# 22 pairs of score blocks beside the experts, and the experts' chain spread over more steps of the conv attention

### What does this kernel compute?

```python
# conv attention, 1024 positions, 8 heads of 16, then two wide heads of 64
scores = einsum('bhqd,bhkd->bhqk', qh, kh) / sqrt(hd)
standard_out = einsum('bhqk,bhkd->bhqd', softmax(scores), vh)
...
fused = silu(combined @ ff_w1.T + ff_b1) @ ff_w2.T + ff_b2
x = group_norm(fused @ out_w.T + out_b) + residual
# token attention, 1024 tokens, 8 heads of 16
t = t + attn(layer_norm(t))
# experts: top 2 of 8
h = gelu(einsum('td,edh->teh', layer_norm(t), w1) + b1)
t = t + einsum('ted,te->td', einsum('teh,ehd->ted', h, w2) + b2, gate_output)
```

### What does the change do?

The token attention takes 44 blocks early instead of 48: the two pairs in the scores' banks are gone, and the first four token steps take 5 blocks each. The first scores of the token attention wait for the experts' banks instead of for the pairs; its first weighing waits for the pairs. The transposed rows of groups 4 and 5 and the first turn of maxima stand between pairs (behind pairs 0, 7 and 16); the pair behind each of them uses the banks `MX` again instead of those that hold the small product. In the conv attention the norm, its transposes, logits, routes, slots and gates stand some steps later, the blocks per step are dealt out anew, and the layer norm's second half takes two blocks' maxima before it waits for the reciprocal root.

```diff
@@ -78,20 +78,20 @@
 ALL_BLOCKS = HEAD_BLOCKS + MULTI * NT * 2
 UNIT = HEAD_BLOCKS // 4
 A_FRONT = 64
-B_EARLY = 48
+B_EARLY = 44
 FAMILIES = {"a0": (0, 0, A_FRONT, 0), "a1": (0, A_FRONT, ALL_BLOCKS, 1), "b": (1, 0, HEAD_BLOCKS, 0)}
 
 
 START_WINDOW = {0: ["pre"], 1: ["norm"]}
-CONV_WINDOW = {0: ["turn_a1_1"], 1: ["tro0"], 2: ["tro1"], 3: ["tro2"], 4: ["tro3"], 7: ["trn0"], 8: ["trn1"],
-               9: ["logits"], 10: ["tra0"], 12: ["turn_a1_2"], 13: ["slots"], 15: ["km0"], 16: ["km1"], 17: ["qm0"],
-               18: ["qm1"], 19: ["tra1"], 20: ["turn_a1_3"], 21: ["trg0"], 22: ["trg1"], 23: ["b20"], 24: ["b21"],
-               26: ["tra2"], 28: ["turn_a1_4"]}
-
-CONV_EXTRA = {5: ["stats_e"], 6: ["norm_e"], 11: ["routes"], 17: ["gates"]}
+CONV_WINDOW = {0: ["turn_a1_1"], 1: ["tro0"], 2: ["tro1"], 3: ["tro2"], 4: ["tro3"], 8: ["tra0"], 9: ["trn0"],
+               10: ["trn1"], 11: ["turn_a1_2"], 12: ["km0"], 13: ["logits"], 15: ["km1"], 16: ["slots"], 18: ["qm0"],
+               19: ["qm1"], 20: ["turn_a1_3"], 22: ["tra1"], 23: ["trg0"], 24: ["trg1"], 25: ["b20"], 26: ["b21"],
+               27: ["tra2"], 28: ["turn_a1_4"]}
+
+CONV_EXTRA = {5: ["stats_e"], 7: ["norm_e"], 15: ["routes"], 21: ["gates"]}
 PARTS_WINDOW = {2: ["tra3"], 4: ["tob0"], 6: ["tob1"], 12: ["tg0"], 14: ["tg1"]}
-EXPERT_WINDOW = {1: ["ff1"], 2: ["ff2"], 3: ["outp"], 4: ["tg2", "post"], 7: ["tr_x"], 8: ["tg3"], 10: ["tr_nb"],
-                 11: ["kB"], 12: ["tg4", "qB"], 13: ["vB"], 17: ["tg5"], 25: ["turn_b_0"]}
+EXPERT_WINDOW = {1: ["ff1"], 2: ["ff2"], 3: ["outp"], 4: ["post"], 5: ["tg2"], 7: ["tr_x"], 8: ["tg3"], 10: ["tr_nb"],
+                 11: ["kB"], 12: ["qB"], 13: ["vB"], 14: ["tg4"], 17: ["tg5"], 25: ["turn_b_0"]}
 TOKEN_WINDOW = {1: ["pre"], 4: ["turn_b_1"], 5: ["norm"], 8: ["kA0"], 9: ["kA1"], 10: ["qA0"], 11: ["qA1"],
                 12: ["turn_b_2"], 13: ["vA0"], 14: ["vA1"], 15: ["c10"], 16: ["c11"], 17: ["vm0"], 18: ["vm1"],
                 19: ["turn_b_3"], 20: ["res0"], 21: ["res1"], 22: ["c20"], 23: ["c21"], 25: ["c30"], 26: ["turn_a0_0"],
@@ -99,20 +99,20 @@
 TOKEN_EXTRA = {0: ["start_pre"], 3: ["start_x1"], 7: ["start_xh"]}
 
 
-CONV_BLOCKS = (4, 3, 3, 3, 3, 0, 1, 5, 5, 4, 0, 1) + (6, 4, 3, 2, 3, 4, 5, 5) + (4,) * 8 + (0,) * 4
-TOKEN_BLOCKS = (5, 4, 4, 3) + (4,) * 8 + (5, 5, 5, 5, 4, 4, 4) + (5, 5, 5, 5, 6, 6) + (5, 5, 5, 6, 6, 5) + (0,)
+CONV_BLOCKS = (4, 3, 3, 3, 3, 1, 3, 2, 4, 4, 2) + (4, 3, 4, 2, 3, 5, 5, 4, 2) + (4,) * 8 + (0,) * 4
+TOKEN_BLOCKS = (5, 5, 5, 5) + (4,) * 8 + (5, 5, 5, 5, 4, 4, 4) + (5, 5, 5, 5, 6, 6) + (5, 5, 5, 6, 6, 5) + (0,)
 
 HALVES = {"ff2": ("ff_act", "ff2_half"), "outp": ("ff2", "outp_half"), "tr_x": ("xr", "trx_half"),
           "tr_nb": ("ln_b", "trn_half"), "kB": ("xh_b", "kb_half"), "qB": ("xh_b", "qb_half")}
 PAIR_SLOT = 14
 SLOT_PAIRS = 2
 TURN_PAIR = UNIT // 2
-ROWS_PAIR = 6
+BETWEEN_PAIRS = {0: "tg4", 7: "tg5", TURN_PAIR: "turn_b_0"}
 LAST_NORM = ("tro", "trn", "logits", "slots", "trg", "b2")
 LAST_TILES = {0: ["tg0", "tg1"], 5: ["tg2"], 9: ["tg3"], 13: ["tg4"], 17: ["tg5"]}
 LAST_RESULT = {0: ["res0", "res1"]}
 SLOTS = TILES + 2
-UNDER_EXPERTS = SLOT_PAIRS * (SLOTS - PAIR_SLOT)
+assert SLOT_PAIRS * (SLOTS - PAIR_SLOT) == B_EARLY // 2
 
 
 def turns_of(counts, blocks):
@@ -367,10 +367,8 @@
 
         def early_banks(d):
 
-            if d < UNDER_EXPERTS:
-                return pair() if d % 2 else ps[:, MX:MX + 2, :]
-            at = (SC, SC + 2, MX)[(d - UNDER_EXPERTS) % 3]
-            return ps[:, at:at + 2, :]
+            turned = sum(at < d for at in BETWEEN_PAIRS)
+            return pair() if (d + turned) % 2 else ps[:, MX:MX + 2, :]
 
 
         with nc.Block() as block:
@@ -726,18 +724,11 @@
                     pe.wait_ge(done["k_even"], 1)
                     pe.wait_ge(done["q1_b"], 2)
                     pe.wait_ge(blocks_used["a1"], ALL_BLOCKS - A_FRONT)
-                if d == 1:
-                    pe.wait_ge(small_free, small["vB"])
-                if d == UNDER_EXPERTS:
-                    pe.wait_ge(gelu_done, NC * TILES)
-                elif d == UNDER_EXPERTS + 1:
-                    pe.wait_ge(y_used, GROUPS)
-                elif d >= UNDER_EXPERTS + 2:
-                    pe.wait_ge(blocks_used["b"], 2 * (d - 2))
-                elif d >= 2:
-                    pe.wait_ge(blocks_used["b"], 2 * (d - 1))
-                if d in (ROWS_PAIR + 1, TURN_PAIR + 1):
-                    pe.wait_ge(small_free, small["turn_b_0" if d == TURN_PAIR + 1 else "tg5"])
+                before = d - 1 if d - 1 in BETWEEN_PAIRS else d - 2
+                if before >= 0:
+                    pe.wait_ge(blocks_used["b"], 2 * (before + 1))
+                if d - 2 in BETWEEN_PAIRS:
+                    pe.wait_ge(small_free, small[BETWEEN_PAIRS[d - 2]])
                 for i in range(2):
                     rows = slice(32 * (h + i), 32 * (h + i + 1))
                     pe.matmul(early_banks(d)[:, i, :], parts[rows, 1, 0, tile * P:(tile + 1) * P],
@@ -874,7 +865,8 @@
                     pe.wait_ge(exp_done[a], 2 * (n - 1) + pr + 1)
                 elif a == 1:
 
-                    pe.wait_ge(blocks_used["b"], B_EARLY)
+                    pe.wait_ge(gelu_done, NC * TILES)
+                    pe.wait_ge(y_used, GROUPS)
                 for j in range(2):
                     h = 2 * pr + j
                     mm = pe.matmul(ps[:, SC + h, :], ks[:, slot_of(a, g), h, t * P:(t + 1) * P],
@@ -891,6 +883,7 @@
                     pe.wait_ge(last_taken, 1)
                 if a == 1 and n == 0:
                     pe.wait_ge(small_free, small["vB"])
+                    pe.wait_ge(blocks_used["b"], B_EARLY)
                 for j in range(GH):
                     c = VW * (2 * j + g)
                     mm = pe.matmul(ps[32 * j:32 * j + 32, OB, :], va[a][:, t, c:c + 2 * HD], prob[:, n % 3, j, :],
@@ -1006,19 +999,15 @@
                         expert_out(s - 2)
                     if conv:
                         for name in small.expert.get(s, ()):
-                            if name != "tg5":
+                            if name not in BETWEEN_PAIRS.values() or not token:
                                 small_product(name)
                     if token and s >= PAIR_SLOT:
                         for i in range(SLOT_PAIRS):
                             d = SLOT_PAIRS * (s - PAIR_SLOT) + i
-                            if d < UNDER_EXPERTS:
-                                early_pair(d)
-                            if d in (ROWS_PAIR, TURN_PAIR):
+                            early_pair(d)
+                            if d in BETWEEN_PAIRS:
                                 pe.wait_ge(blocks_used["b"], 2 * d)
-                                small_product("turn_b_0" if d == TURN_PAIR else "tg5")
-                if token:
-                    for d in range(UNDER_EXPERTS, B_EARLY // 2):
-                        early_pair(d)
+                                small_product(BETWEEN_PAIRS[d])
                 if not token:
                     for name in small.token.get(0, ()):
                         small_product(name)
@@ -1159,7 +1148,7 @@
                         exps(0, n)
                     for name in small.conv.get(n, ()):
                         small_product(name)
-                    if n == 12:
+                    if n == 17:
                         act.wait_ge(done["gate_diff"], 1)
                         act.activation(ex[:, :, :], logit[:, :, :], ACT.Exp).then_inc(done["gate_exp"], 1)
             if conv:
@@ -1303,6 +1292,8 @@
                                   ).then_inc(done[f"ln_var_{name}"], 1)
 
             def layer_norm(src, name):
+                reduce_next()
+                reduce_next()
                 dve.wait_ge(done[f"ln_rstd_{name}"], 1)
                 link(dve.scalar_tensor_tensor(out=nb[:, :], in0=mv[:, :, 0], scalar=-1.0, in1=rs[:, :],
                                               op0=ALU.mult, op1=ALU.mult))
@@ -1669,13 +1660,9 @@
                         if s >= PAIR_SLOT:
                             for i in range(SLOT_PAIRS):
                                 d = SLOT_PAIRS * (s - PAIR_SLOT) + i
-                                if d < UNDER_EXPERTS:
-                                    reduce_pair(d)
+                                reduce_pair(d)
                                 if d == TURN_PAIR:
                                     small_product("turn_b_0")
-                if token:
-                    for d in range(UNDER_EXPERTS, B_EARLY // 2):
-                        reduce_pair(d)
             if front and not token:
                 start_pre()
                 small_product("pre")
```

### What does the profiler show before the change?

The page is one execution under the profiler, slowest core; times in us unless marked ns, Lnnn a source line. Parts: engine busy times, 40 slices in busy tenths (PEclk is TensorE's granted clock), DMA queues, the critical chain, the costliest instruction groups (busy, mean ns, idle before and its releaser), DMA issues. The chain is left out here.

```text
span 3334.8 us, 43735 instructions
## 1 busy us (share of the span) xinstructions
PE 2882.7 (86%) x15510; PEld 1211.6 (36%) x15510; DVE 2229.2 (67%) x4251; ACT 1727.6 (52%) x2592; POOL 639.9 (19%) x558
## 2 busy tenths in 40 slices
PE   4889898998889898998989898898989988898945
PEld 1224432263224532263223632254322622344324
DVE  4664876668774786658775687658765687747840
ACT  1355465555555464555555565554555565554613
POOL 3010230104120230103220140102310050102322
PEclk9699898998999898998989899998989999998967
DMA  4004530163103630154201730144301631035324
GB/s 105 1 21 140 113 64 5 49 186 73 27 14 100 159 65 2 52 166 84 37 14 54 193 65 13 41 131 101 64 9 45 186 73 27 14 122 137 64 73 141
DMA packets 171571, 252.50 MB, mean 76 GB/s; under 512 B 26323, under 2 KB 80287, under 8 KB 171215
## 3 DMA queue, kind: packets, MB, share of 16 engines
q1 hardware_dynamic: 162127, 230.65, 27.3%
q0 software_dynamic: 9216, 18.89, 2.2%
HBM read 192.59 MB, written 56.86 MB: 75 GB/s over the span
## 5 line engine op out<-in xcount | busy, mean ns | idle before, releaser
L1336 DVE TENSOR_REDUCE blockmax<-ps 128x1 f32<-128x512 f32 x1728 | 1135.5, 684 | 397.8 <-PE ps L705 389.2
L1150 ACT ACTIVATE prob<-ps 128x1024 f32<-128x1024 f32 x1024 | 996.2, 1021 | 527.9 <-PE ps L880 518.5
L705 PE MATMUL ps<-ks,qs 96*128 96x512 bf16 x1728 | 688.6, 414 | 200.1 <-DVE blockmax L1336 127.7
L880 PE MATMUL ps<-qs,ks 99*128 99x512 bf16 x2048 | 631.7, 400 | 5.4 <-ACT prob L1150 4.5
L705 PEld LDWEIGHTS ps<-ks,qs 96*128 96x128 bf16 x1728 | 165.4, 102 | 860.2 <-DVE blockmax L1336 655.6
L1195 ACT ACTIVATE prob<-ps,b1t 128x128 f32<-128x128 f32 x828 | 236.7, 369 | 205.4 <-PE ps L983 203.2
L896 PE MATMUL ps<-prob,va_b 128*32 128x512 f32 x2048 | 287.0, 634 | 5.3 <-ACT prob L1150 5.3
L880 PEld LDWEIGHTS ps<-qs,ks 99*128 99x128 bf16 x2048 | 197.5, 102 | 247.2 <-issue 65.5
L896 PE MATMUL ps<-prob,va_a 128*32 128x512 f32 x2048 | 286.5, 633 | 0.0
L589 POOL TENSOR_TENSOR rs<-vn,vec 128x1 f32<-128x1 f32 (+1 forms) x43 | 42.9, 997 | 1253.7 <-DVE vn L1281 884.7
L1347 DVE TENSOR_REDUCE blockmax<-ps 128x2 f32<-128x1024 f32 x192 | 225.4, 1221 | 45.9 <-PE ps L743 44.9
(11 more groups left out here) (229 smaller groups left out, 3344.6 us busy)
## 6 DMA issues: line engine op xcount, KB each, us to landing
shared<-in_w SPq DMA_DIRECT2D x108, 256.0 KB, 3.1
prob<-in_w SPq DMA_DIRECT2D x108, 256.0 KB, 3.3
parts_dram<-parts SPq DMA_DIRECT2D x34, 768.0 KB, 4.8
ks<-parts_dram SPq DMA_DIRECT2D x204, 128.0 KB, 4.2
qs<-parts_dram SPq DMA_DIRECT2D x204, 128.0 KB, 6.3
routed<-in_w SPq DMA_DIRECT2D x90, 256.0 KB, 3.4
xe<-in_w SPq DMA_DIRECT2D x54, 256.0 KB, 3.1
oatt<-in_w SPq DMA_DIRECT2D x54, 256.0 KB, 3.1
```

The source lines that it names most:

```text
L705: pe.matmul(ps[:, MX + n % 2, :], qs[0:ROWS, slot, h, tile * P:(tile + 1) * P], ks[0:ROWS, slot, h, cols(k)], start=True, stop=True).then_ ...
L880: mm = pe.matmul(ps[:, SC + h, :], ks[:, slot_of(a, g), h, t * P:(t + 1) * P], qs[:, slot_of(a, g), h, cols(q)], start=True, stop=True)
L1150: act.activation(prob[:, n % 3, 2 * pr:2 * pr + 2, :], ps[:, SC + 2 * pr:SC + 2 * pr + 2, :], ACT.Exp, scale=HD ** -0.5).then_inc(exp_done ...
L1336: dve.tensor_reduce(blockmax[:, unit_of(j), cell_of(j), k:k + 1], ps[:, MX + n % 2, :], AX.X, ALU.max).then_inc(blocks_used[f], 1)
```

### How long did it take before?

| | before |
|---|---|
| median of 3 runs | 3337.78 us (3337.1 to 3339.4) |
| profiled execution, its own time | 3336.73 us |
| its span in the trace | 3334.8 us |
| TensorE (PE) busy | 2882.7 us, 86% |
| VectorE (DVE) busy | 2229.2 us, 67% |
| ScalarE (ACT) busy | 1727.6 us, 52% |
| mean granted TensorE clock | 0.933 |

### What was expected?

The prediction took TensorE, busy 2883 of 3335 us, to set the pace; 4.5 + 2.0 - 1.2 = 5.3 us per image, 42 us for eight, less a little for moved waits, gave 3302 us, range 3278 to 3332.

### Faster or slower?

The kernel now needs 1.2% less time.

| | before | changed |
|---|---|---|
| median | 3337.46 us | 3306.98 us |
| executions | 3337.1 to 3339.4 | 3283.7, 3303.5, 3310.4 (and 3525.3) |
| ratio | 1 | 0.988 (0.9851 to 0.9909) |

What follows compares the result with a forecast made beforehand.

Steps and rivals of the forecast that it cites:

- waits beside the experts: Beside the experts: three TensorE waits shrink or vanish, a new one of about 0.7 us appears; net 2.0 us gained per image.
- four moved blocks: Token attention's first steps: four blocks leave the 4.23 us wait, cost 0.4 to 0.6 us each; about 1.2 us lost.
- The stop at the layer norm: Conv attention: 4.65 us of waits plus an estimated 2 to 3 us of low clock mostly go; 4.5 us net per image.
- the outputs' copy: Conv attention: the first transpose of the outputs now stands right behind the step that makes them; no separate size given.
- unnamed waits for blocks: Conv attention: some waits for blocks will come up elsewhere; no separate size, allowed for in the 4.5 us net.
- The two extra maxima in the norm: Conv attention's layer norm: two maxima run while the reciprocal root is awaited; part of the 4.5 us net, no own size.
- A projection's wait of 1.40 us: Beside the experts: TensorE's 1.40 us wait where a projection stood behind the rows of group 4 shrinks or vanishes.
- the transposes of group 5: Beside the experts: the 0.73 us wait behind the rows of group 5 shrinks or vanishes.
- the wait at the maxima's turn: Beside the experts: about 0.6 of 1.95 us goes, since the next pair no longer needs that bank.
- the second pair: Beside the experts: a new wait of about 0.7 us, since this pair now shares banks with the first.
- The rival named in the prediction: Conv attention: stops only spread over other steps, since every block still passes VectorE; 3350 us, chance of slower 0.12.
- Its other half: Same rival: the four blocks and the new waits add 1.5 us per image, giving 3350 us.

### Why was the prediction right, and where its sum was off?

The kernel became 30.5 us faster by the medians, 3.8 us per image, and 1.2% or 40 us by the ratio, 5.0 us per image; a repetition gave 0.9%. The prediction had added up 4.5 us per image from the conv attention and 2.0 us from waits beside the experts, less 1.2 us for four moved blocks, and took a little off the 5.3 us. The main cause is the conv attention: with its part of the change alone the kernel took 3292.4 us against 3336.8, a ratio of 0.987 (0.985 to 0.989), which is all that the whole change gains (0.988, 0.985 to 0.991). The sum came out near in part by luck: the conv attention gave more than forecast, the moved blocks took more, and the waits beside the experts did not shrink as they were to.

**The stop at the layer norm (forecast 4.5 us per image, measured 5.6 with that part alone).** The prediction read three waits of TensorE, 4.65 us, and a granted clock of 0.66 around them, and expected most of both to go, less some new waits. It was so: the waits for blocks of one conv attention fell from 6.3 to 2.5 us, the norm's wait of 1.4 us vanished, and three small waits came up (1.3 us for the routing's counts, 1.2 us for the wide heads' projections, 0.5 us for the outputs' copy). The prediction had named only the last, beside unnamed waits for blocks. It had also not seen a second stop of 2.5 us in four waits, at the routing, with 6.8 to 13.7 us at the low clock behind it. The conv part alone leaves 1.8 us in two waits there, and a low stretch in four turns of eight: a gain that the forecast did not hold. In one turn before and one with the conv part alone, 2.6 us of the 6.7 us saved were idle time and 4.1 us were the same matmuls at a higher clock. The share of the idle time is steady: in six traces with this conv part it is 10.6 to 11.6 us per turn instead of 14.4. That of the clock is not: the time at the low level is 7.7 to 17.6 us instead of 17.1. The two extra maxima in the norm, which the prediction counted among the reasons, have no part in it that shows: without them the kernel took 0.9865 of before, with them 0.988. What did it is the greater distance between the steps of the experts' chain with the blocks dealt out anew; these two were not tried apart.

**The waits beside the experts (forecast 2.0 us per image): the total about right, the mechanism not.** The kernel with the conv part and all of this, but without the four moved blocks, took 3272.4 us, 19.9 us less than with the conv part alone: 2.5 us per image, 2.2 by the ratios. But the waits that were to shrink did not do so together. A projection's wait of 1.40 us came back in part as 0.42 us at the next one; the transposes of group 5 of the experts' rows had cost 0.73 us behind them and now wait 1.41 us for the pair ahead; the wait at the maxima's turn went from 1.95 to 1.36 us and the second pair has a new one of 0.83 us, both as forecast. That is 4.08 us before and 4.02 us after. The stretch is nevertheless 1.4 us shorter in the traces (91.9 and 90.5 us). Half of it is idle time, of which 0.3 us came from a small product that now waits 0.43 us instead of 0.75, because the transposes of group 2 stand a slot later, which the prediction had not counted. The other half is the same work at a higher clock, with 11.9 us at the low level instead of 13.2. What makes up the rest of the 2.2 to 2.5 us was not isolated.

**The four blocks moved into the token attention (forecast 1.2 us lost per image, measured 2.5 to 3.8): the term that was mis-sized.** Putting them back made the kernel 20 to 30 us faster, 0.9819 of before against 0.988 and 0.991 for the changed kernel in two sets of runs. The forecast took them at 0.4 to 0.6 us each, and at nearly equal clock that is what they cost: 133.67 us against 131.59, 2.1 us for four. The stretch before them shortened by 0.7 us, little as the prediction thought, because the first scores do wait for the maxima's transfer (2.20 us in the trace after). That leaves a loss of about 1.4 us at equal clock, close to the forecast. What it left out is the clock. In two turns of eight of a repeated run TensorE's granted clock stayed at 0.50 for 23.9 us at the start of the token attention, and the one of these turns that can be measured up to the next conv attention took 140.3 us where others, with 10.2 or 13.7 us there, took 133.7 to 136.0. With the four blocks moved, three turns of 24 in three traces had such a stretch; in the four traces with the pairs in their place none of 32 had one over 13.7 us. Part of the 2.5 to 3.8 us is also clock in the conv attention, 2.3 us of 5.1 between two traces, and nothing here shows that the moved blocks cause that part.

So the rest of the change by itself makes the kernel 0.43% slower (ratio 1.0043), and the three parts roughly add: 5.4 us gained, 2.2 gained, 2.5 to 3.8 lost, by the ratios. The rival named in the prediction was that the conv attention's stops are only spread over other steps. It came in part: the stops fell from 4.65 and 2.5 us to waits of 1.9 us or less, and idle time fell by about 3 us, but low clock of 3 to 14 us now follows some of the new waits. Its other half, that the moved blocks and new waits would cost 1.5 us per image, did come, but not the 3350 us that it was to lead to.

Why the low clock lasts 10 us in some turns and 24 in others stays open. The order of the blocks does not decide it: with the two pairs back and the same five blocks in the first four steps the kernel took 0.9816 of before, and no low stretch at the start of its token attention lasted over 13.7 us. What the two pairs in the wait before the token attention do to the clock was not tried by itself.

### What carries over to other kernels?

A chain of small steps on another engine that ends in TensorE's program should be spread until TensorE no longer reaches its end first; here that was worth about 3 us of idle time per turn in every trace, and up to 4 us more where the clock came back with it. Filler work that stands in a wait which something else ends is nearly free, and moving it behind the wait has its price: here four blocks cost 2.1 us per image in the stage that took them, at equal clock, against 0.7 us saved before it, and more where the clock stayed low. Add up the waits of a stretch before and after: here three of them shrank or vanished and others took their place. Put a change back in parts: this one held a gain of 1.8% and a loss of 0.6 to 0.9%.

### What did the runs show of the hardware?

The time for one and the same program in one run varied from turn to turn with the clock: the token attention up to the next conv attention took 133.7 and 140.3 us for the same 609 matmul records, at a mean granted clock of 0.99 and 0.93. The records knew only two levels, 1.00 (2.4 GHz) and 0.50 (1.2 GHz). The changed kernel ran from 3284 to 3318 us in all executions but the one of 3525 us, the kernel before from 3335 to 3343 us.

The Trainium skill's page "TensorE: Matmul & The Clock Gate", section "Part 1: The HAM clock gate", says that the number of slow matmuls at a kernel's start differs between runs of the same kernel. These traces show a difference of that kind within one run, at the start of a stage: low stretches of 10.2, 13.7 and 23.9 us at the same place in different turns.

VectorE's maximum of a 128x512 block out of PSUM took 0.68 us and that of a 128x1024 pair 1.22 us (medians in the trace of the changed kernel), so 512 more columns cost 0.54 us. The Trainium skill's page "VectorE: DVE Perf Modes", section "The perf-mode tier table", gives this reduction only its slowest mode wherever the data lie; the traces do not contradict it, since no block took less than 0.62 us, but no run here has blocks elsewhere to compare.
